# Eight-core Trainium2 block (ternary FFN, state-space scan, ternary FFN): the identity packed with the input rows, the weight sums and signs in another order on DVE and ACT, a bank of its own for a transpose, and the scan's work in another order

### Which function is being tuned?

```python
def bitlinear(x, w):                       # layer norm, then ternary weights
    xn = layer_norm(x)
    x_hat = xn + absmax_quant(xn) - xn     # 128 levels of the row's maximum
    gamma = jnp.mean(jnp.abs(w))           # needs the whole of w
    w_hat = jnp.sign(jnp.round(w / (gamma + EPS))) * gamma
    return jnp.einsum('bsd,od->bso', x_hat, w_hat)

def ffn(x):                                # w_fc 1024x256, w_proj 256x1024
    return bitlinear(gelu(bitlinear(x, w_fc)), w_proj)

def attn(u):                               # state-space block
    z, xBC, dt_raw = split(u @ in_proj_w.T)
    x, B, C = split(silu(causal_conv4(xBC) + conv_b))
    dt = softplus(dt_raw + dt_bias)
    # h_t = exp(dt_t A) h_(t-1) + dt_t B_t x_t ;  y_t = C_t h_t + D x_t
    y = chunked_scan(x, dt, -exp(A_log), B, C) + x * D
    yg = y * silu(z)
    yn = yg * rsqrt(mean(yg * yg) + EPS) * norm_weight
    return yn @ out_proj_w.T

x = x + 0.5 * ffn(layernorm(x))
x = x + attn(layernorm(x))
x = x + 0.5 * ffn(layernorm(x))
```

### What was edited?

The identity matrix comes in front of the input rows in one array, which is loaded in two pieces (identity and first two tiles, then the other two); before it came by a queue of ACT. The transposes of the second half of the rows get another PSUM bank, so that they follow the first at once. DVE takes the statistics of both halves first, and the magnitude of w_fc ahead of `rest(0)`; the signs are made per pair of blocks; `rest(1)`, the second magnitude and the small scale operations change places. On TensorE there are fewer warm-up products, and the column sum of w_proj comes behind all of `project(0, ...)`. In the scan the transposes come ahead of `carried(2n)`, the state has three buffers, ACT squares first, and at the end `norm(4)`, `turn_rows(4)`, `high(4)`, `rest(4)` and `hidden(2, 0)` move forward.

```diff
@@ -46,7 +46,7 @@
-WARM0, WARM1, WARM2, WARM3, WARM4, WARM6, WARM9 = 7, 4, 2, 4, 5, 1, 4
+WARM0, WARM1, WARM2, WARM3, WARM4, WARM6, WARM9 = 7, 3, 1, 2, 3, 1, 4
...
@@ -72,10 +72,12 @@
-        x0, x1, x2, x3 = [sb(f"x{i}", [P, TILES, DM]) for i in range(4)]
-
-
-        ident_sb, ones_sb = sb("ident_sb", [P, P]), sb("ones_sb", [P, P])
+        front_sb = sb("front_sb", [P, P + TILES * DM])
+        ident_sb, x0 = front_sb[:, 0:P], front_sb[:, P:].rearrange("p (t d) -> p t d", d=DM)
+        x1, x2, x3 = [sb(f"x{i}", [P, TILES, DM]) for i in range(1, 4)]
+
+
+        ones_sb = sb("ones_sb", [P, P])
         ones_f16 = sb("ones_f16", [P, P], f16)
...
@@ -126,7 +128,7 @@
         bT, cb, xs, xd = sb("bT", [P, 2, DS]), sb("cb", [P, 2, P]), sb("xs", [P, 2, DI]), sb("xd", [P, 2, DI])
-        state, state_new = sb("state", [P, 2, DI]), sb("state_new", [P, DI])
+        state, state_new = sb("state", [P, 3, DI]), sb("state_new", [P, DI])
         y_scan, y_skip, yg, yg_sq = [sb(n, [P, DI]) for n in ("y_scan", "y_skip", "yg", "yg_sq")]
...
@@ -157,7 +159,8 @@
-        l_u, l_ident, l_fc, l_proj, l_win, l_tail = sem("l_u"), sem("l_ident"), sem("l_fc"), sem("l_proj"), sem("l_win"), sem("l_tail")
+        l_front = [sem(f"l_front{h}") for h in range(2)]
+        l_fc, l_proj, l_win, l_tail = sem("l_fc"), sem("l_proj"), sem("l_win"), sem("l_tail")
...
@@ -227,7 +230,7 @@
         def rows_bank(u):
-            return ps_c if u == 2 else ps_n
+            return {1: ps_x, 2: ps_c[:, :]}.get(u, ps_n[:, :])
...
@@ -243,7 +246,9 @@
         def _(sp):
-            sp.dma_start(flat(x0), u).then_inc(l_u, 16)
+            first = P + HT * DM
+            sp.dma_start(front_sb[:, 0:first], front[:, 0:first]).then_inc(l_front[0], 16)
+            sp.dma_start(front_sb[:, first:], front[:, first:]).then_inc(l_front[1], 16)
             sp.dma_start(flat(w_fc_raw), w_fc).then_inc(l_fc, 16)
...
@@ -316,11 +321,12 @@
             for n in range(TILES):
+                if n == TILES - 1:
+                    norm(4)
                 if n >= 1:
...
                     skip(n + 1)
-            norm(4)
             rms_scale(TILES - 1)
...
@@ -338,8 +344,6 @@
         def _(act):
-            act.dma_start(ident_sb[:, :], ident).then_inc(l_ident, 16)
-
             nc.scalar.preload_act_table_set("gelu_and_others")
...
@@ -348,7 +352,7 @@
                 dst = xm if STAGE[u] == 1 else xhi[STAGE[u]]
-                nc.scalar.activation(dst[:, :, part], halves(rows_bank(u)[:, :]), ACT.Copy).then_inc(s_xhi, 1)
+                nc.scalar.activation(dst[:, :, part], halves(rows_bank(u)), ACT.Copy).then_inc(s_xhi, 1)
...
@@ -366,38 +370,36 @@
-            def fc_sign(k, part):
-                cols = slice(part * HID // 2, (part + 1) * HID // 2)
-                nc.scalar.activation(w_fc_sign[:, k, cols], w_fc_raw[:, k, cols], ACT.Sign).then_inc(s_sign, 1)
+            def fc_sign(j):
+                cols = slice(2 * j * P, 2 * (j + 1) * P)
+                nc.scalar.activation(w_fc_sign[:, :, cols], w_fc_raw[:, :, cols], ACT.Sign).then_inc(s_sign, 1)
...
-            act.wait_ge(l_ident, 16)
+            act.wait_ge(l_front[0], 16)
             nc.scalar.activation(diag_sb[:, 0:P], ident_sb[:, :], ACT.Copy).then_inc(s_mask, 1)
...
             high(0)
+            high(1)
             act.wait_ge(l_fc, 16)
             nc.scalar.activation(w_fc_mag[:, 0, :], w_fc_raw[:, 0, :], ACT.Abs, accum_out=fc_abs[:, 0:1]).then_inc(s_abs, 1)
-            fc_sign(0, 0)
-            fc_sign(1, 0)
-            high(1)
-            fc_sign(0, 1)
-            fc_sign(1, 1)
+            for j in range(PAIRS):
+                fc_sign(j)
+            act.wait_ge(s_fcs, 1)
+            gelu(0, 0)
             act.wait_ge(l_proj, 16)
             nc.scalar.activation(w_proj_mag[:, 0:PAIRS, :], w_proj_raw[:, 0:PAIRS, :], ACT.Abs, accum_out=proj_abs[:, 0:1]).then_inc(s_abs2, 1)
-            act.wait_ge(s_fcs, 1)
-            gelu(0, 0)
+            gelu(0, 1)
             proj_sign(0)
...
             top(0, 0)
-            gelu(0, 1)
             top(0, 1)
-            proj_sign(1)
             gelu(0, 2)
             top(0, 2)
+            proj_sign(1)
             gelu(0, 3)
...
@@ -510,14 +512,15 @@
             for n in range(TILES):
+                if n >= 1:
+                    squared(n - 1)
                 if n < TILES - 1:
...
                     turned(n - 1)
-                    squared(n - 1)
+            high(4)
             squared(TILES - 1)
             turned(TILES - 1)
-            high(4)
             gelu(2, 0)
...
@@ -565,7 +568,7 @@
                 if u < 2:
-                    dve.wait_ge(l_u, 16)
+                    dve.wait_ge(l_front[u], 16)
                 elif u < 4:
...
@@ -594,7 +597,7 @@
                 dve.wait_ge(s_xhi, u + 1)
-                nc.vector.tensor_tensor(xlo[stage][:, :, part], halves(ps_n[:, :]), xhi[stage][:, :, part], ALU.subtract).then_inc(s_xlo, 1)
+                nc.vector.tensor_tensor(xlo[stage][:, :, part], halves(rows_bank(u)), xhi[stage][:, :, part], ALU.subtract).then_inc(s_xlo, 1)
...
@@ -661,38 +664,38 @@
             stats(0)
+            stats(1)
             normed(0)
-            stats(1)
             normed(1)
-            rest(0)
             dve.wait_ge(l_fc, 16)
             magnitude(w_fc_mag[:, 1, :], w_fc_raw[:, 1, :], fc_abs[:, 1:2], s_abs)
+            rest(0)
             threshold(fc_s, s_tot, s_red, s_thr, 0)
...
                 cols = slice(2 * j * P, 2 * (j + 1) * P)
-                dve.wait_ge(s_sign, 2 if j < PAIRS // 2 else 4)
+                dve.wait_ge(s_sign, j + 1)
                 nc.vector.scalar_tensor_tensor(w_fc_tern[:, :, cols], w_fc_mag[:, :, cols], fc_s[:, 1:2], w_fc_sign[:, :, cols],
...
             nc.vector.tensor_scalar(fc_s[:, 5:6], fc_s[:, 0:1], 1.0 / (DM * HID), LEAST, ALU.mult, ALU.max).then_inc(s_fcs, 1)
-            rest(1)
+            fc_ternary(1)
             dve.wait_ge(s_fcs, 2)
             nc.vector.tensor_scalar(fc_s[:, 6:7].bitcast(i32), fc_s[:, 5:6].bitcast(i32), EXPONENT, None, ALU.bitwise_and).then_inc(s_fcs, 1)
-            fc_ternary(1)
+            fc_ternary(2)
             dve.wait_ge(s_fcs, 3)
             nc.vector.reciprocal(fc_s[:, 7:8], fc_s[:, 6:7]).then_inc(s_fcs, 1)
-            fc_ternary(2)
+            fc_ternary(3)
+            dve.wait_ge(l_proj, 16)
+            magnitude(w_proj_mag[:, PAIRS:KG, :], w_proj_raw[:, PAIRS:KG, :], proj_abs[:, 1:2], s_abs2)
             dve.wait_ge(s_fcs, 4)
...
             nc.vector.scalar_tensor_tensor(g_square, fc_s[:, 6:7], 1.0 / (GTOP * GTOP * HID), fc_s[:, 6:7], ALU.mult, ALU.mult).then_inc(s_fcs, 1)
-            dve.wait_ge(l_proj, 16)
-            magnitude(w_proj_mag[:, PAIRS:KG, :], w_proj_raw[:, PAIRS:KG, :], proj_abs[:, 1:2], s_abs2)
-            fc_ternary(3)
+            rest(1)
             threshold(proj_s, s_tot2, s_red2, s_thr2, 4)
...
@@ -810,11 +813,11 @@
                     dve.wait_ge(s_state, c)
-                    nc.vector.tensor_tensor(state_new[:, :], ps_grown[c % 2], state[:, c % 2, :], ALU.add).then_inc(s_add, 1)
+                    nc.vector.tensor_tensor(state_new[:, :], ps_grown[c % 2], state[:, c % 3, :], ALU.add).then_inc(s_add, 1)
                     dve.wait_ge(s_add, c)
-                    since(dve, s_carried, c - 1)
+                    since(dve, s_carried, c - 2)
                     grown = state_new[:, :]
-                nc.vector.tensor_tensor(heads(state[:, (c + 1) % 2, :]), heads(grown), wide(hopT[:, c, :]), ALU.mult).then_inc(s_state, 1)
+                nc.vector.tensor_tensor(heads(state[:, (c + 1) % 3, :]), heads(grown), wide(hopT[:, c, :]), ALU.mult).then_inc(s_state, 1)
...
@@ -858,8 +861,8 @@
                 gate(n)
+            rest(4)
             residual(TILES - 2)
-            rest(4)
             residual(TILES - 1)
...
@@ -928,7 +931,8 @@
                 pe.wait_ge(s_xn, HT * (u + 1))
-                since(pe, s_xlo, splits(u))
+                if u != 1:
+                    since(pe, s_xlo, splits(u))
                 if u == 4:
...
@@ -1006,35 +1010,33 @@
             warm(WARM0)
-            pe.wait_ge(l_ident, 16)
-            pe.wait_ge(l_u, 16)
+            pe.wait_ge(l_front[0], 16)
             warm(WARM1)
             turn_rows(0)
+            turn_rows(1)
             warm(WARM2)
-            turn_rows(1)
             pe.wait_ge(l_fc, 16)
...
             warm(WARM4)
-            for j in range(PAIRS - 1):
+            for j in range(PAIRS):
                 hidden(0, j)
...
             nc.tensor.matmul(ps_tot[:, 4:6], ones_sb[:, :], proj_abs[:, :], start=True, stop=True).then_inc(s_tot2, 1)
-            hidden(0, PAIRS - 1)
             hidden(1, 0)
+            hidden(1, 1)
             pe.wait_ge(s_consts, 4)
             project(0, 0)
-            hidden(1, 1)
             project(0, 1)
+            project(0, 2)
+            hidden(1, 2)
+            project(0, 3)
             pe.wait_ge(s_gelu, 3)
...
```

(21 more changed lines are left out.)

### What does the profiler show before the change?

How to read it: one execution, slowest core, us unless ns; L and a number is a source line. 1 busy time by engine, 2 the same in 40 slices (tenths; PEclk the granted TensorE clock), 3 DMA queues, 4 the chain that set the end, 5 groups by cost and what they waited for, 6 DMA issues and landing times. The chain is left out here.

```text
span 127.3 us, 1725 instructions; the slowest of 8 cores (124.1 to 127.3 us)
## 1 busy us (share of the span) xinstructions
PE 106.1 (83%) x577; PEld 68.8 (54%) x577; DVE 87.1 (68%) x215; ACT 63.9 (50%) x122; POOL 23.8 (19%) x42
## 2 busy tenths in 40 slices
PE   5365988899987979999999989989919989999700
PEld 2022656688864848844433335425518769888400
DVE  0077399957878799999929899699192365459750
ACT  4017849974392765899595041140314098566000
POOL 2022000000433260041334006023402020004030
PEclk9999999999999999999999999999985599999996
DMA  2999991000000000000000000000000000000211
GB/s 48 232 288 331 321 310 81 0 5 0 3 3 0 5 0 0 0 0 0 0 0 0 0 0 5 3 0 0 0 0 0 0 0 5 0 0 0 90 52 43
DMA packets 1453, 5.81 MB, mean 46 GB/s; under 512 B 160, under 2 KB 800, under 8 KB 928
## 3 DMA queue, kind: packets, MB, share of 16 engines
q1 hardware_dynamic: 1296, 5.59, 14.1%
q10 hardware_dynamic: 144, 0.07, 0.2%
HBM read 5.13 MB, written 0.52 MB: 44 GB/s over the span
## 5 line engine op out<-in xcount | busy, mean ns | idle before, releaser
L357 ACT ACTIVATE g<-ps_a,fc_s 128x512 f32<-128x512 f32 x14 | 9.5, 681 | 13.8 <-PE ps_a L961 13.8
L603 DVE SCALAR_TENSOR_TENSOR g_parts<-g,fc_s,g_parts 128x512 f16<-128x512 f32 x16 | 11.7, 748 | 4.2 <-ACT g_parts L362 4.2
L1003 PE MATMUL ps_q<-ones_f 128*128 128x512 f16 x26 | 10.6, 556 | 4.1 <-DMA ident_sb<-in_ident 2.8
L959 PE MATMUL ps_a<-xhi,w_fc_tern 128*128 128x256 f16 x56 | 13.3, 278 | 0.3 <-DVE w_fc_tern L676 0.3
L961 PE MATMUL ps_a<-xlo,w_fc_tern 128*128 128x256 f16 x56 | 13.2, 277 | 0.0
L362 ACT ACTIVATE g_parts<-g,fc_s 128x512 f16<-128x512 f32 x16 | 11.5, 721 | 0.5
L274 POOL TENSOR_TENSOR g_rstd<-g_eps,neg_half 128x2 f32<-128x2 f32 x4 | 3.2, 805 | 40.2 <-DVE g_eps L627 40.2
L1173 PE MATMUL ps_c<-tail_sb,ygT 128*128 128x256 f32 x32 | 9.8, 457 | 0.0
L574 DVE BATCH_NORM_STATS2 xstat<-x 128x6 f32<-128x256 f32 x12 | 4.5, 418 | 6.5 <-DMA x<-in_u 6.4
L1173 PEld LDWEIGHTS ps_c<-tail_sb,ygT 128*128 128x128 f32 x32 | 6.8, 225 | 3.6 <-issue 1.5
L991 PE MATMUL ps_p<-w_proj_tern,g_parts 128*128 128x257 f16 x64 | 8.4, 274 | 0.0
(11 more groups left out here) (182 smaller groups left out, 231.7 us busy)
## 6 DMA issues: line engine op xcount, KB each, us to landing
w_in_raw<-in_w_in SPq DMA_DIRECT2D x1, 1344.0 KB, 16.5
tail_sb<-in_tail SPq DMA_DIRECT2D x1, 1042.0 KB, 17.7
w_fc_raw<-in_w_fc SPq DMA_DIRECT2D x1, 1024.0 KB, 9.6
w_proj_raw<-in_w_proj SPq DMA_DIRECT2D x1, 1024.0 KB, 12.6
x<-in_u SPq DMA_DIRECT2D x1, 512.0 KB, 5.6
out<-x SPq DMA_DIRECT2D x4, 128.0 KB, 2.3
ident_sb<-in_ident ACTq DMA_DIRECT2D x1, 64.0 KB, 6.5
```

Of the source, the lines that this page charges most:

```text
L357: nc.scalar.activation(g[:, i % 3, :], hidden_bank(r, j), ACT.Gelu, scale=fc_scale).then_inc(s_gelu, 1)
L603: nc.vector.scalar_tensor_tensor(pair_view(glo, r, j), halves(g[:, i % 3, :]), g_scale, pair_view(ghi, r, j), ALU.mult, ALU.subtract).then ...
L959: nc.tensor.matmul(bank[:, b * HALF:(b + 1) * HALF], w_fc_tern[:, k, cols], xhi[STAGE[u]][:, k, tok], start=(k == 0), stop=False)
L1003: nc.tensor.matmul(bank, ones_f16[:, :], ones_f16[:, :].unsqueeze(1).to_broadcast([P, 4, P]), start=True, stop=True)
```

### What were the times without the change?

| | |
|---|---|
| time, median of 3 (lowest to highest) | 129.39 us (128.41 to 129.46) |
| the profiled execution: its time, and its span (slowest core) | 129.13 us, 127.3 us |
| spans of the eight cores | 124.1 to 127.3 us |
| mean granted TensorE clock of the cores | 0.935 to 0.988 |
| busy on the slowest core: PE, DVE, ACT, POOL | 83%, 68%, 50%, 19% |
| granted clock from 92 to 101 us, slowest core | 0.64 |
| PE busy in the same 9 us | 6.23 us |
| DVE passes for the low part of the hidden values (L603): count, mean | 16, 748 ns |

### What happened to the run time?

New time over old: 0.9587, so faster.

| | before | after |
|---|---|---|
| time, median (lowest to highest) | 128.90 us (128.16 to 129.46) | 122.96 us (122.84 to 123.48) |
| ratio to before, 95% interval | | 0.9587 (0.9544 to 0.963) |
| the profiled execution: time, span of the slowest core | 129.13, 127.3 us | 122.90, 121.1 us |
| spans of the eight cores | 124.1 to 127.3 us | 119.0 to 121.1 us |

The change made the kernel faster by 4.1% by the ratio (5.3 us of 128.9); the medians lie 5.9 us apart. From the page of the kernel after, slowest core (core 1): the span and the granted clock in 40 slices.

What follows compares the result with a forecast made beforehand. It took the first feed-forward stage as bound by the chain from weights' absolute sums to products, and the scan by TensorE; 0.7 - 1.2 - 1.9 - 1.5 = -3.9 us gave 125.5 us from 129.4, range 123.3 to 127.9.

Steps and rivals of the forecast that it cites:

- The opening: First feed-forward stage, called stage one in the prediction: 0.7 us slower in all.
- The step behind it: First feed-forward stage: an earlier first block leaves about 0.9 us before the projections; the later column sum then delays the moments.
- The first ternary block: First feed-forward stage: starts about 1.9 us earlier, by an earlier w_fc sum and four warm-up products taken out ahead.
- the moments: First feed-forward stage on DVE: begin 0.3 to 1.3 us later, since w_sum and two low-part passes follow the later column sum.
- The scan: TensorE sets the pace; transposes ahead of the first carried product let the mask come sooner: 1.2 us faster.
- a gap of 0.58 us: Scan, ahead of the products inside a tile: goes from two of TensorE's rounds, 1.2 us.
- The wait for GpSimd's power: End of scan: DVE stood 2.70 us for the power; issued before the RMS scale, it brings the last gate 1.9 us forward.
- The clock and the hidden product: End of scan: less TensorE idle time keeps most of the clock, hidden product no longer waits behind last output product: 1.5 us.
- The case for a slower kernel: Whole kernel: strongest way to the other side, 130.8 us; slower by over 1% had chance 0.03.
- The later column sum: First feed-forward stage, in the slower case: w_proj's column sum behind all four projections of the first half costs its full 1.3 us.
- The clock would fall as before: End of scan, in the slower case: granted clock falls as before, or for longer because hidden products start sooner in it.
- The scan's freed time: Scan, in the slower case: the time gained there is lost in waits for DVE; no separate size given.

### Why was the prediction right in its direction and too small in its size?

The prediction was 125.5 us from 129.4, a fall of 3.9 us; measured were 122.96 us against 128.9, a ratio of 0.9587 with an interval of 0.9544 to 0.963, or 5.3 us. **The gain comes from the order of work in the scan and at its end.** With the opening put back as it was, the kernel took 123.09 us, the same. The scan's order alone gave 125.40 us (3.5 us), the end's order alone 124.94 us (3.6 us). On a core whose clock never fell, the way from the first product of the scan to the first projection of the third stage fell from 37.58 to 33.62 us; where the clock fell before, it had been up to 40.24 us. Of the 3.96 us, the end's order alone gives 2.23; the scan's order adds 1.73, and 1.35 of these go again when the two carried products of a round are kept apart.

Between the slowest cores of the two profiled executions the first projection of the third stage came 5.99 us sooner, where the forecast's terms make 3.9. The four terms, one by one:

**The opening was forecast as 0.7 us slower.** The scan began 0.57 us later on the slowest core and 0.44 us later in the mean, and in the time nothing can be told (123.09 us with the old opening, 122.96 with the new one). The step behind it held: the lead was real, and the place of the column sum of w_proj gave it back. The first ternary block came 2.98 us sooner on the slowest cores, where 1.9 were forecast; the first rows landed sooner too (first statistics at 3.96 us instead of 6.38), which was no term of the sum. DVE waited 4.22 us for the column sum, and the moments began 0.60 us later than before, within the 0.3 to 1.3 us forecast. With that one sum put back behind the second projection the kernel took 120.46 us, 2.5 us less. So the lead and the loss were both larger than forecast, and they cancelled.

**The scan was forecast at 1.2 us, by a gap of 0.58 us ahead of the products inside a tile that would go twice.** Up to the output product of tile 1, the last one on which the end of the scan waits, it gained 1.39 us (21.41 to 20.02). The size is near and the mechanism was mostly another, so the agreement is luck. What was overlooked is that the new order puts the two carried products side by side. Each is a 128x64 weight against 512 columns, and they write different halves of the partitions. Apart, each took 1.07 us; adjacent, both took 1.08 us. With transposes between them again, and all else as changed, a full-clock core needed 21.02 us for that stretch: 1.00 of the 1.39 us is pairing, and 0.39 us is left for all the rest, the gap among it. To the next output product the whole scan gained 2.53 us and pairing 2.15, but the last gated rows don't wait for that product; of these further 1.14 us only 0.34 arrive at the first projection. The Trainium skill's page "TensorE: Matmul & The Clock Gate", section "Part 3: Packing small matmuls — row/col tiling", says that products at different tile positions of the array run at the same time; the 1.08 us for the pair agrees.

**The wait for GpSimd's power was forecast at 1.9 us, and that is what it gave.** DVE had stood 2.70 us for the power, which was queued behind the RMS scale. From the output product of tile 1 to the transposes of the last gated rows it took 9.49 us before and 7.61 after. With the end's order alone it is 7.61 us too, and with the scan's order alone 7.60, because ACT's earlier square lets the RMS scale pass before. Two remedies for one wait were in the change, and the sum rightly counted it once. Behind both the rows' statistics set the start: the normalized rows begin 4.60 us behind that output product in all three kernels, instead of 6.49.

**The clock and the hidden product were forecast at 1.5 us; on the slowest core they gave 3.3, and this term was mis-sized.** From the transposes of the last gated rows to the first projection of the third stage it took 9.28 us before and 5.99 after. On core 0, whose clock had not fallen, it was 6.69 and 6.00, so the order has 0.7 us (half of it the 0.34 us of pairing) and the clock 2.6 us on the slowest core. Over the eight cores the clock had cost 0 to 2.7 us there, 1.5 us in the mean, so with the order the mean core gained 2.2 us; but the time is that of the slowest core. The 1.8 us missing in this term are nearly all of the difference between forecast and measurement. That TensorE's idle time there would shrink and the clock would then stay was right. The wait for the last gated rows and the clock behind it were: before, 2.77 us, and the clock fell on six of eight cores; with the scan's order alone, 2.02 us, and it fell on five; with both orders, 1.55 us, with the transposes of the normalized rows (0.64 us) done ahead of it, and it stayed at 1.00 on all; with the end's order alone, 0.44 us, with these transposes ahead of it too, and it stayed on all. Whether the shorter wait or the work in front of it keeps the clock was not separated.

The case for a slower kernel, 130.8 us, had three parts. The later column sum would cost 1.3 us: it cost 2.5 us and more, and the lead paid for it. The clock would fall as before: it did not. The scan's freed time would be lost in waits for DVE: of the 2.5 us gained up to the output product of tile 2 about 0.8 were.

### What carries over to other kernels?

Look at what stands next to each narrow product: two that use half of the array's columns each cost as much as one when they are neighbours, and twice as much with a transpose between them. When an earlier load or sum brings a lead, follow it to the first wait of an engine that works in order; here one column sum, moved behind two projections, cost 2.5 us and ate the whole lead. Where two changes cure the same wait, price them together, not as a sum. And take what a stage gains at the product on which the next work waits: here the scan looked 2.5 us faster at one output product and was 1.4 us faster at the one that counted. Where the clock falls on some cores and not on others, price it on the slowest core.

### What did the runs show of the hardware?

- Whether TensorE is at its high rate when the first real products come can differ between the cores of one execution. In the changed kernel the three warm-up products behind the sum over partitions took 1.44 us on core 1 and 0.81 us on core 0; ahead of its transposes TensorE had stood idle for 2.13 us on core 1 and 1.40 us on core 0. The hidden products started every 0.21 us at the low level (1.2 GHz) and every 0.11 us at the high one (2.4 GHz). The Trainium skill's page "TensorE: Matmul & The Clock Gate", section "What's actually happening", says that the slow state is the default and activity releases it; these rows agree.
- There is a third level of the granted clock, 0.81. Two profiled executions show it. By the mean clocks of their cores (0.81 to 0.88), five of six executions with eight more warm-up products met it, all four with the carried products apart, one of five with the scan's order alone and one of four with the column sum put back; the kernels before and after never did. What brings it on was not shown. In the profiled execution with the carried products apart it was on cores 2, 3, 6 and 7 over the scan, and 1.00 on the others; in another execution of that kernel it was cores 4 to 7 that had the low clock (0.84 to 0.87 in the mean of the span). The Trainium skill's page "TensorE: Matmul & The Clock Gate", section "Seeing it yourself", tells of a current limit that takes a whole die to 13/16 of the clock. The 0.81 agrees with that share; the whole die agrees with the second of these executions and not with the first, where it was two cores of each.
- The end of the first load differs from core to core: before, the first statistics began at 4.71 to 6.87 us, and this spread of 2.2 us was still there at the scan (62.54 to 64.65 us). With the load in two pieces it was 3.62 to 4.69 us. The scan still began at 62.43 to 64.80 us; there the first hidden products ran at the high level on one core and at the low one on seven.
